# A graph layer with gathers and scatters: gathers in front of a pair's scatters, 391 edge tiles, one product from PSUM, and x of the first batches loaded group by group

**Profiler page.** The page is one execution under the profiler, slowest core; times in us unless marked ns, Lnnn a source line. Parts: engine busy times, 40 slices in busy tenths (PEclk is TensorE's granted clock), DMA queues, the critical chain, the costliest instruction groups (busy, mean ns, idle before and its releaser), DMA issues. The chain is left out here.

```text
span 1572.3 us, 28888 instructions
## 1 busy us (share of the span) xinstructions
PE 1270.3 (81%) x8524; PEld 1119.7 (71%) x8524; DVE 932.0 (59%) x4681; ACT 817.4 (52%) x1877; POOL 1294.7 (82%) x1054
## 2 busy tenths in 40 slices
PE   6999999999998777777767666777766718888884
PEld 5888888888887666666666666667656617777774
DVE  4777777777776444444444444434444508999998
ACT  3666666666665333343433333333333404988986
POOL 7777888888888888888878888877788859999997
PEclk9999999999999888888888899878898968999998
DMA  9993444444444444444444454444544458999984
GB/s 368 383 377 82 69 66 67 66 68 68 67 68 65 66 59 58 59 63 63 60 58 59 68 79 74 59 63 61 98 59 59 55 114 367 387 405 398 400 333 178
DMA packets 114761, 220.74 MB, mean 140 GB/s; under 512 B 17264, under 2 KB 77232, under 8 KB 111024
## 3 DMA queue, kind: packets, MB, share of 16 engines
q0 software_dynamic: 75264, 64.68, 30.2%
q1 hardware_dynamic: 27936, 136.82, 22.0%
q10 hardware_dynamic: 11408, 17.39, 4.3%
HBM read 121.43 MB, written 97.40 MB: 139 GB/s over the span
## 5 line engine op out<-in xcount | busy, mean ns | idle before, releaser
L329 POOL DMA_INDIRECT acc<-shared,row_sb x392 | 627.0, 1600 | 135.6 <-issue 104.3
L716 DVE TENSOR_TENSOR shared<-shared 128x192 f32<-128x192 f32 x196 | 70.3, 359 | 549.8 <-ACT shared L581 549.8
L480 PE MATMUL XTZ<-constants_sb,x_shared 128*128 128x128 f32 x588 | 117.7, 313 | 205.2 <-DMA x_shared<-x_odd,src_sb 202.3
L316 POOL DMA_INDIRECT x_shared<-xa,src_sb x196 | 201.3, 1027 | 60.4 <-issue 43.0
L316 POOL DMA_INDIRECT x_shared<-x_odd,src_sb x196 | 199.0, 1016 | 59.7 <-issue 47.2
L480 PEld LDWEIGHTS XTZ<-constants_sb,x_shared 128*128 128x128 f32 x588 | 66.2, 151 | 234.9 <-DMA x_shared<-x_odd,src_sb 221.3
L589 ACT COPY shared<-XTZ 128x384 f32<-128x384 f32 x196 | 93.9, 479 | 260.7 <-PE XTZ L480 260.7
L440 PE MATMUL OC<-constants_sb,shared 128*128 128x193 f32 x784 | 227.6, 376 | 0.0
L423 PE MATMUL OC<-shared 128*128 128x161 f32 x784 | 196.6, 336 | 2.8 <-ACT shared L553 2.1
L553 ACT ACTIVATE shared<-OC,is_last 128x161 f32<-128x161 f32 x392 | 155.3, 396 | 68.4 <-PE OC L427 32.3
L427 PE MATMUL OC<-shared 128*128 128x161 f32 x782 | 188.5, 326 | 0.0
(11 more groups left out here) (92 smaller groups left out, 2686.4 us busy)
## 6 DMA issues: line engine op xcount, KB each, us to landing
acc<-xnt_zeros SPq DMA_DIRECT2D x50, 644.0 KB, 6.7
out<-shared SPq DMA_DIRECT2D x97, 320.0 KB, 10.0
x_shared<-xa SPq DMA_DIRECT2D x13, 2254.0 KB, 11.1
shared<-acc SPq DMA_DIRECT2D x13, 2254.0 KB, 15.9
dstrow_sb<-dst_rows ACTq DMA_DIRECT2D x49, 288.0 KB, 3.6
acc<-shared,row_sb POOLq DMA_INDIRECT x392
x_shared<-x_last SPq DMA_DIRECT2D x13, 448.0 KB, 11.4
x_shared<-xa,src_sb POOLq DMA_INDIRECT x196, 2.8
```

Source lines behind the costliest of these rows:

```text
L316: pool.indirect_dma_start(out=x_sb[:, slot, j * ROWA:(j + 1) * ROWA], out_offset=None, in_=(xa, x_odd)[j], in_offset=bass.IndirectOffsetOn ...
L329: pool.indirect_dma_start(out=acc, out_offset=bass.IndirectOffsetOnAxis(ap=row_sb[:, t:t + 1], axis=0), in_=comb_sb[:, k % RING, j, :], in ...
L480: last = nc.tensor.transpose(XT[:, b * P:(b + 1) * P], x_sb[:, x_slot(a), column:column + P], ident_sb[:, :])
```

**Timings so far.**

| | value |
|---|---|
| three runs | 1578.6, 1578.34, 1573.76 us (median 1578.34) |
| profiled execution, its span | 1574.12 us, 1572.3 us |
| busy over the span | PE 81%, DVE 59%, ACT 52%, POOL 82% |
| 700 to 1000 us: POOL, PE, DVE busy | 242.48, 216.19, 131.94 us of 300 |
| 1270 to 1290 us: POOL, PE, DVE busy | 11.95, 0, 0 us of 20 |
| 1400 to 1500 us: POOL, DVE, ACT busy, DMA share | 99.53, 93.19, 88.17 us of 100, 1.01 |
| last scatter begins, first work of the node stage on POOL | 1284.56 us, 1292.28 us |

**Reference program.**

```python
f_s, f_v = linear(x_s, lin1_w0) * attr, linear(x_v, lin1_w1) * attr
weight = silu(edge_scalars @ fc_w1 / sqrt(8)) @ fc_w2 / sqrt(64)       # 192 per edge
gs, gv = f_s[edge_src], f_v[edge_src]                                  # gather
edge_feat = concat(gs*ys*w1, sum(gv*yv, -1)*w4/sqrt(3), gs*yv*w2, gv*ys*w3)
mid = segment_sum(edge_feat, edge_dst, N) / sqrt(16)                   # scatter with add
conv = lin2(mid) * attr
angle = 0.1 * (mid_s @ lin3_w) / sqrt(96) * attr
out = layernorm(x + cos(angle) * sc(x) * attr + sin(angle) * conv)
```

**Patch.** There are four parts. The gathers that fall between two scatters of a pair and the next now all stand in front of the two scatters. 391 tiles of edges are gathered and scattered in place of 392 (50,000 edges fill 390.6 tiles); the rest of the work keeps 392, and the host lays the edges out by 391 tiles to a partition. The product `tm` reads F in PSUM in place of ScalarE's copy of it, and TensorE waits for that product before it writes F anew. x of the first three batches is loaded group by group, each group when its own part of the ring is free, and all three ahead of the accumulator; batch 2 stood behind the first two accumulator loads.

```diff
             def load_x(b):
                 g, count = BATCHES[b]
                 if b < LOADED:
-                    ring_free(XL_COLUMNS + (b * BATCH + count) * G * ROWA)
+                    for i in range(count):
+                        ring_free(XL_COLUMNS + (b * BATCH + i + 1) * G * ROWA)
+                        sp.dma_start(xn_sb[:, b, i * G:(i + 1) * G, :], batch_rows(xa, b)[:, i * G:(i + 1) * G, :]
+                                     ).then_inc(xn_in[b], 16)
...
-            load_x(0)
-            load_x(1)
+            for b in range(LOADED):
+                load_x(b)
             for j in range(2):
-                sp.wait_ge(scattered[j], 16 * NPAIR)
-            load_acc(0)
-            load_acc(1)
-            load_x(2)
-            load_acc(2)
+                sp.wait_ge(scattered[j], 16 * len(range(j, edge_tiles, 2)))
+            sp.wait_ge(comb_copied, NT)
+            for b in range(LOADED):
+                load_acc(b)
...
-            left, over = NT - 2 * AHEAD, NT - 2 * TAIL
-            for t in range(NT):
-                scatter(t)
+            left, over = edge_tiles - 2 * AHEAD, NT - 2 * TAIL
+            for t in range(0, NT, 2):
                 if t < over:
-                    for n in range(t * left // over, (t + 1) * left // over):
+                    for n in range(t * left // over, (t + 2) * left // over):
                         gather(2 * AHEAD + n)
+                for u in range(t, min(t + 2, edge_tiles)):
+                    scatter(u)
...
                     wait(pe, f_copied, k)
+                    wait(pe, tm_done, k)
...
+                    f_ps = F[:, 0:2 * ROW].rearrange("p (j c) -> p j c", j=2)
...
-                    nc.vector.tensor_tensor(tm_sb[:, :, :, :], f[:, :, NS:ROW].rearrange("p j (d c) -> p j d c", d=3),
+                    nc.vector.tensor_tensor(tm_sb[:, :, :, :], f_ps[:, :, NS:ROW].rearrange("p j (d c) -> p j d c", d=3),
...
+    edge_tiles = -(-src.shape[0] // P)
```

More of the change, by code:

```diff
@@ L50, in wait, with gnn_program @@
         eng.wait_ge(sem, count)
-def gnn_program(nc, xa, x_odd, x_last, src, dst, dst_rows, ea4, ea8t, constants, acc, out):
+def gnn_program(nc, edge_tiles, xa, x_odd, x_last, src, dst, dst_rows, ea4, ea8t, constants, acc, out):
     fp32, i32, u16 = mybir.dt.float32, mybir.dt.int32, mybir.dt.uint16
@@ L85, in group_rows, with wait_gathered, wait_x @@
         return batch_rows(t, b)[:, i * G:(i + 1) * G, :]
+    def wait_gathered(eng, pair):
+        tiles = len(range(2 * pair, min(2 * pair + 2, edge_tiles)))
+        eng.wait_ge(gathered[pair % GATHER_SEMS], pair // GATHER_SEMS * 32 + tiles * 16)
+    def wait_x(eng, b):
+        eng.wait_ge(xn_in[b % LOADED], 16 * (BATCHES[b % LOADED][1] + b // LOADED))
     ZEROS = acc.shape[0] // (SPARE * P)
@@ L254, in load_x @@
                     sp.wait_ge(triga_done, b - LOADED + 1)
-                sp.dma_start(xn_sb[:, b % LOADED, 0:count * G, :], batch_rows(xa, b)).then_inc(xn_in[b % LOADED], 16)
+                    sp.dma_start(xn_sb[:, b % LOADED, 0:count * G, :], batch_rows(xa, b)).then_inc(xn_in[b % LOADED], 16)
             def load_acc(b):
@@ L350, in multiply_angle @@
                 pool.wait_ge(acc_in[slot], (b // LOADED + 1) * 16)
-                pool.wait_ge(xn_in[slot], (b // LOADED + 1) * 16)
+                wait_x(pool, b)
                 if b:
@@ L476, in _ @@
                                      start=True, stop=True).then_inc(z_ready, 1)
-                    pe.wait_ge(gathered[a % GATHER_SEMS], (a // GATHER_SEMS + 1) * 32)
+                    wait_gathered(pe, a)
                     wait(pe, xt_copied, a)
@@ L491, in transposes @@
                 if i == 0:
-                    pe.wait_ge(xn_in[b % LOADED], (b // LOADED + 1) * 16)
+                    wait_x(pe, b)
                     pe.wait_ge(xl_in[b % LOADED], (b // LOADED + 1) * 16)
@@ L698, in _ @@
                 if k < NPAIR:
-                    dve.wait_ge(gathered[k % GATHER_SEMS], (k // GATHER_SEMS + 1) * 32)
+                    wait_gathered(dve, k)
                     nc.vector.tensor_tensor(q_sb[:, k % SLOTS, :, :], ea4_sb[:, 2 * k:2 * k + 2, :],
@@ L934, in layouts @@
 def layouts(x, src, dst, edge_attr_4, edge_attr_8, node_vec1, sc_w0, sc_w1, lin1_w0, lin1_w1, fc_w1,
-            fc_w2, lin2_w0, lin2_w1, lin3_w, tiles):
+            fc_w2, lin2_w0, lin2_w1, lin3_w, tiles, edge_tiles):
     n, e = x.shape[0], src.shape[0]
@@ L941, in layouts, with by_tile @@
     xa[:n, 0], xa[:n, 1:1 + NV], xa[:n, 1 + NV:] = node_vec1[:, 0], x[:, NS:], x[:, :NS]
[L942 to L949, removed]
+    def by_tile(values, fill):
+        padded = np.full((P * edge_tiles,) + values.shape[1:], fill, values.dtype)
+        padded[:e] = values
+        whole = np.full((P, tiles) + values.shape[1:], fill, values.dtype)
+        whole[:, :edge_tiles] = padded.reshape((P, edge_tiles) + values.shape[1:])
+        return whole
+    src_p, dst_p = by_tile(src.astype(np.int32), 0), by_tile(dst.astype(np.int32), n)
+    ea4, ea8 = by_tile(edge_attr_4, 0), by_tile(edge_attr_8, 0)
     def by_component(w, rows_grouped, cols_grouped):
@@ L1006, in layouts @@
         "x_last": np.ascontiguousarray(xa[:, 1 + P:]),
[L1007 to L1010, removed]
+        "src": src_p,
+        "dst": dst_p,
+        "dst_rows": np.ascontiguousarray(np.ascontiguousarray(np.concatenate([dst_p.T, np.full((1, P), -1, np.int32)])).view(np.uint16)[:, ::2]),
+        "ea4": ea4,
         "ea8t": np.ascontiguousarray(ea8.reshape(P, tiles // 2, 2, EDGE_S).transpose(1, 2, 3, 0)
@@ L1023 @@
     tiles = -(-max(n + 1, src.shape[0]) // (P * 2 * G)) * 2 * G
+    edge_tiles = -(-src.shape[0] // P)
     arrays = layouts(*(np.asarray(a) for a in (
         x, src, dst, edge_attr_4, edge_attr_8, node_vec1, L0_gnn_sc_w0, L0_gnn_sc_w1, L0_gnn_lin1_w0,
-        L0_gnn_lin1_w1, L0_gnn_fc_w1, L0_gnn_fc_w2, L0_gnn_lin2_w0, L0_gnn_lin2_w1, L0_gnn_lin3_w)), tiles)
+        L0_gnn_lin1_w1, L0_gnn_fc_w1, L0_gnn_fc_w2, L0_gnn_lin2_w0, L0_gnn_lin2_w1, L0_gnn_lin3_w)), tiles, edge_tiles)
     nc = bacc.Bacc("TRN2", target_bir_lowering=False, num_devices=1)
@@ L1031 @@
     args["out"] = nc.dram_tensor("out", [tiles * P, ROW], mybir.dt.float32, kind="ExternalOutput").ap()
-    gnn_program(nc, **args)
+    gnn_program(nc, edge_tiles, **args)
     r = run_bass_kernel_spmd(nc, [arrays], core_ids=[0])
```

**Predicted.** Until about 1290 us GpSimd, issuing indirect DMAs one after the other, was taken as the bound. Gains of 3.2, perhaps 1, 0.35 plus perhaps 1, and about 1 us were put at 6 us: 1572.5 us, range 1563 to 1579.

**Effect.** Change in run time: -0.38%.

The changed kernel takes 1569.94 us (median of nine runs, 1566.4 to 1571.81) against 1576.28 us of the kernel before (nine runs, 1573.76 to 1578.78). The ratio is 0.9962, 95% interval 0.995 to 0.9974: 6 us less, 4.1 to 7.9 us.

What follows compares the result with a forecast made beforehand.

Steps and rivals of the forecast that it cites:

- the product as a term of about 1 us: VectorE's product: one operand less from SBUF may shorten a few GpSimd issues, by about 1 us altogether.
- One scatter and one gather less, 3.2 us: GpSimd's issues until about 1290 us: one scatter and one gather with their gaps leave the path, 3.2 us.
- The order of the gathers, 1 us: Gathers ahead of a pair's scatters: perhaps 1 us back from GpSimd's waits for an earlier scatter.
- The node stage, 1.35 us: Behind the last scatter: the 0.35 us stall before batch 1 and perhaps 1 us of the first wait go.
- The way to the slower side: Last gathers and scatters: third batch's x delays landings, 0.5 us on some 25 scatters, ending near 1588 us; slower 0.10.

**Why the prediction was right in its total and wrong in its terms.**

The forecast was a gain of 6 us to 1572.5 us. Measured were 1569.94 us against 1576.28 us, 6 us by the ratio. The total fits; the terms do not, and that they came out at the right total is luck: one term was far too small, and others did not come. (The terms named in the forecast sum to 3.2 + 1 + 1.35 + 1 = 6.55 us, which it put at 6, and it counted from 1578.34 us, the median of three runs.)

**Main cause.** The 6 us come mostly from the one VectorE product (`tm`, 128x192, once per pair of tiles) that reads F in PSUM in place of SBUF. Alone it made the kernel 5.0 us faster (2.7 to 7.4); with all else of the change kept and only the product put back on SBUF, the ratio to the kernel before was 0.9991 (0.9975 to 1.0007), so nearly all of the gain was gone. The product is no faster itself (359 and 358 ns) and VectorE is not on the path. GpSimd is: it issues indirect DMAs one after the other, and an issue that begins while VectorE multiplies two operands from SBUF is often long, that is, a gather takes 1.07 us or more in place of 1.02, or a scatter 1.64 us or more in place of 1.57. With the product on SBUF, 80 of 138 such issues were long; with the product on PSUM, 0 of 126. Such an issue goes on when the product ends: each of the 80 was longer by what was left of the product at its begin, 0.14 to 0.31 us, less 0.12 us on average. Four more products per pair from SBUF made the kernel 7.8 us slower than four more from PSUM, with 9.7 us more busy time on GpSimd for the same issues; both kernels had TensorE's new wait, so it is the operand's place and not the wait. The Trainium skill's page "SBUF — State Buffer", section "SBUF: two separate sides", says that VectorE and GpSimd share one pair of SBUF ports as an exclusive lock, which a VectorE instruction with two SBUF inputs takes against a GpSimd operation that reads SBUF. The trace agrees in both: the counts go by the operand's place, and the lengthened issues wait for the product's end.

**The step that failed: the product as a term of about 1 us.** The prediction sized "one VectorE operand less from SBUF" from the spread of the scatters about their mean, and put it last and smallest. It measured 5.0 us alone, and 4.6 us by the ratios with and without it in the changed kernel (0.9962 and 0.9991). The direction and the reason were right; the size was not. In the trace of the kernel before, GpSimd had 100 long issues between 160 and 1240 us, 16.7 us above 1.57 and 1.02 us together, and all 100 began while VectorE ran an instruction with two SBUF inputs: 65 during the 128x256 comparison of destinations (`scalar_tensor_tensor`), 11 during the product, the rest during two other `tensor_tensor` instructions. Of the 307 that began while VectorE was idle, none was long. But issues that began during the product were lengthened by only 1.2 us in all, so a count of these alone would have given the 1 us of the forecast again; only the runs showed the 5 us.

**One scatter and one gather less, 3.2 us.** Alone the 391 tiles gave 2.7 us (0.6 to 4.6), which fits. But the changed kernel with 392 tiles took 1567.02 us, ratio 0.9945 (0.9924 to 0.9966), and was not slower than the whole, 1569.94 us and 0.9962 (0.995 to 0.9974). So this term, the largest of the forecast, is not seen within the whole.

**The order of the gathers, 1 us.** The prediction expected it from shorter waits for an earlier scatter. Alone the order gave 2.7 us (0.6 to 4.7), but not that way: these waits were 20.2 us with it and 15.2 us before, and the trace shows no other source. The 391 tiles and the product without the order and the new loads of x took 1566.45 us, ratio 0.9945, no less gain than the whole. The parts don't add: alone they sum to 11.7 us, together they give 6, with some 2 us of uncertainty on each.

**The node stage, 1.35 us.** This did not come. With x of the third batch loaded earlier, the first waits behind the last scatter were to shrink. The first wait for the accumulator went from 6.16 to 5.99 us, the stall before batch 1 from 0.35 to 0.37 us, and from the last scatter to the end passed 287.74 us before and 287.71 us after. The new loads of x alone gave a ratio of 0.9992 (0.9979 to 1.0006).

**The way to the slower side**, x landing among the last gathers and scatters and holding them up, is not shown. Waits for an earlier scatter did rise, from 15.2 to 22.7 us, one of them 2.17 us at the third scatter behind the last gather. But the rise does not go with the new loads of x: these waits were 28.1 us with the new loads alone, and only 11.0 us in the changed kernel with 392 tiles and 11.4 us in the changed kernel with the product on SBUF, both of which have the new loads. The new loads alone were not measurably slower.

**What stays open.** Issues that begin during the product account for only a part: their lengthening above 1.57 and 1.02 us sums to 1.7 us on average in a trace with the product on SBUF and 0.3 us with it on PSUM, while all issues together differ by 4.4 us (19.7 and 15.3 us on average), near the gain. The rest is in issues that begin during other VectorE instructions; why these are lengthened less too was not settled. Nor was it settled why the 391 tiles carry nothing within the whole.

**What to carry to other kernels.**

Where GpSimd's indirect DMAs set the pace, look at what VectorE runs when an issue begins, even if VectorE is far from the path: an instruction with both inputs in SBUF can lengthen the issue, and the same instruction with one input in PSUM does not. In the changed kernel 47 of the 67 long issues left began during the 128x256 comparison, which still has both inputs in SBUF; no run moved one of them. Look at the spread of issue times, not at their mean: 1.600 and 1.596 us look alike, and hide that 100 long issues became 67. When parts of a change are worth 1 to 3 us against a spread of 5 us between runs, take a part out of the whole as well as testing it alone, and multiply the suspected cost.

**What was not expected of the hardware.**

An issue's length depends on what ran just before it. In the changed kernel a second gather right behind the first is shorter (median of 85: 0.98 us in place of 1.02), and the scatter behind them is longer (1.62 us in place of 1.57; GpSimd's timeline of the changed kernel):

```profile
704.24 1.02 POOL L327 DMA_INDIRECT x_shared<-xa,src_sb  x1 [0.30 <-DMA acc<-shared,row_sb]
705.56 0.98 POOL L327 DMA_INDIRECT x_shared<-x_odd,src_sb  x1 [0.30 <-issue]
706.84 1.62 POOL L340 DMA_INDIRECT acc<-shared,row_sb  x1 [0.30 <-issue]
708.76 1.58 POOL L340 DMA_INDIRECT acc<-shared,row_sb  x1 [0.30 <-issue]
```

The 0.04 us saved at the gather is lost again at the scatter. The gap of 0.30 us ahead of an issue is the same whatever stands before it. And with four more products per pair VectorE took some 205 us more of work without moving the end (ratio 0.9986, 0.997 to 1.0002), as long as one operand came from PSUM.
